# A four-stage graph network with routed experts: streams by graph, attention inside the experts, W1 per tile

### Which function is being tuned?

```python
x = x + gnn0(ln(x), adj)      # agg = adj @ x; h = silu(rmsnorm(agg @ W1 + b1) * w); out = h @ W2 + b2   (H = 512)
x = x + moe0(ln(x))           # 8 experts, top 2 by x @ Wg + bg: gelu(x @ W1[e] + b1[e]) @ W2[e] + b2[e]   (H = 512)
x = x + gat1(ln(x), adj)      # Xp = x @ W_a; A = Xp Xp^T, normed by its rows; leaky, mask, softmax; att @ x + bias; elu
x = x + moe1(ln(x))           # 16 experts, top 2: relu(x @ w1[e] + b1[e]) @ w2[e] + b2[e]                (F = 256)
                              # moe1 ends with a layer norm of x + moe, times gamma, plus beta
```

### What does the change do?

- The first GNN layer, the attention and the last norm become one stream for each graph, with each part's place in the order given by a table of lags, in units of a step of the plan.
- `Plan` holds fixed times. The attention of the graphs of one chunk of the first routed layer is placed among the expert tiles of the next chunk; the first two chunks of the second routed layer are placed among what is left of the attention and its expert tiles.
- The chunks are 20, 20, 24 in the first layer and 20, 20, 12, 12 in the second.
- W1 of an expert is fetched from DRAM for each row tile, on ScalarE's DMA queue, into a ring of 4; the copy out of the shared buffer is gone. Each layer has W2, b1 and b2 of its own.
- A row tile's transpose and its output share one of two banks, by parity; before, one bank held all transposes and another all outputs.
- The powers -1/2 of one step (of the norm, of the RMS norm or the magnitudes, of the gate's norm) are one GpSimd instruction; before, each was one.
- DRAM is zeroed from SyncE's queue in pieces during the first layer, instead of three transfers at the start of ScalarE's stream.
- The first expert's rows are gathered into `kept`; the last norm works on pairs of graphs, its scaling on ScalarE.

```diff
-FIRST_CHUNKS = (28, 36)
-SECOND_CHUNKS = (20, 22, 22)
+FIRST_CHUNKS = (20, 20, 24)
+SECOND_CHUNKS = (20, 20, 12, 12)
...
-    def copy_W1(self, eng, copy, layer, n, e):
-        if n >= 2:
-            eng.wait_ge(self.hid_summed, n - 1)
-        copy(self.W1[:, n % 2, 0:layer.F], self.c.W1[:, bass.ds(e * layer.F, layer.F)]).then_inc(self.W1_done, 1)
+    def fetch_W1(self, act, layer, n, e):
+
+        w = n % self.W1_RING
+        if n >= self.W1_RING:
+            act.wait_ge(self.hid_summed, n - self.W1_RING + 1)
+        act.dma_start(self.W1[:, w, 0:layer.F], layer.W1[bass.ds(e * P, P), :]).then_inc(self.W1_in[w], 16)
...
     def tensor_turn(self, pe, n):
         q, _ = self.place[n]
         pe.wait_ge(self.x_in[q % self.RING], (q // self.RING + 1) * 16)
-        if n >= 1:
-            pe.wait_ge(self.xT_done, n)
-        pe.transpose(self.xT_ps[:, 0:P], self.x[:, self.row(n)], self.c.ident[:]).then_inc(self.x_turned, 1)
-        self.turned = n + 1
+        self.wait_bank_read(pe, n % 2)
+        pe.transpose(self.tile_ps[n % 2][:, 0:P], self.x[:, self.row(n)], self.c.ident[:]).then_inc(self.x_turned, 1)
+        self.bank_read[n % 2] = (self.xT_done, n + 1)
...
         @block.scalar
         def _(act):
-            for dram in scratch["x_rows"]:
-                act.dma_start(dram.rearrange("(p r) d -> p r d", p=P),
-                              c.zero_row[:].unsqueeze(1).to_broadcast([P, dram.shape[0] // P, D])).then_inc(zeroed, 16)
...
-        for chunk in first:
-            graphs += chunk.T // 2
-            gated = self.mlp[graphs - 1 + DA + 1]
-            scattered, worked = self.chunk(chunk, gated, scattered, worked, 2.05)
...
-        self.attention = Clock(worked + 1.0, (B, 5.8), (DC + 1, 4.0))
...
+        b0, b1, b2 = first
+        self.mlp = Clock(-4.0, (33, 6.9), (7, 4.5))
...
+        self.scatter = {b0.number: Clock(148.0, (40, 1.75)), b1.number: Clock(219.0, (40, 1.35)),
+                        b2.number: Clock(275.0, (48, 1.28))}
+        self.experts = {b0.number: self.tiles(b0, 234.0, 2.0), b1.number: self.tiles(b1, 334.0, 3.0),
+                        b2.number: self.tiles(b2, 482.0, 2.9)}
+        self.gather = {b0.number: Clock(338.0, (10, 7.5)), b1.number: Clock(487.0, (10, 8.0)),
+                       b2.number: Clock(650.0, (12, 8.0))}
+        self.attention = {b0.number: Clock(340.0, (11, 8.8), (6, 6.0)), b1.number: Clock(490.0, (11, 8.8), (6, 6.0)),
+                          b2.number: Clock(652.0, (13, 8.5), (6, 6.0))}
```

More of the change, by code:

```diff
@@ L367, in pool @@
[L367 to L393, removed]
@@ new lines, with power, powered, wait_square_free @@
+    PLACE = dict(x=0, rms=2, gate=4)
+    def power(self, buf, of, n):
+        k = self.PLACE[of]
+        return buf[:, (n + self.POW_OF[of]) % 2, k:k + 2]
+    def powered(self, of, n):
+        return n + self.POW_OF[of]
+    def wait_square_free(self, eng, of, n):
+        if self.powered(of, n) > 2:
+            eng.wait_ge(self.powers_done, self.powered(of, n) - 2)
+    def sync(self, sp, clock, n):
+        yield clock[n + self.lag["load"]]
+        if n >= 2:
+            sp.wait_ge(self.stats_done, n - 1)
+        sp.dma_start(tiles(self.xs, n, 2), token_rows(self.x_dram, n, 2)).then_inc(self.x_in[n % 2], 16)
+        if n >= 2:
+            sp.wait_ge(self.adj_turned, n - 1)
+        sp.dma_start(self.adj[:, n % 2], self.adj_rows[n]).then_inc(self.adj_in[n % 2], 16)
@@ L395, in tensor_hidden, with pool @@
+    def pool(self, pool, clock, n):
+        yield clock[n + self.lag["x_b2"]]
+        pool.wait_ge(self.x_in[n % 2], (n // 2 + 1) * 16)
+        if n >= 2:
+            pool.wait_ge(self.x_done, n - 1)
+        pool.tensor_tensor(self.x_b2[:, n % 2], tiles(self.xs, n, 2), self.c.a_b2[:], ALU.add
+                           ).then_inc(self.x_b2_done, 1)
     def tensor_hidden(self, pe, n, k):
-        if n is None:
-            return
+        pe.wait_ge(self.aggT_done, n + 1)
         if n >= 1:
@@ L609, in __init__, with graphs @@
         self.y_dram = y_dram[0:self.NT * P, :]
+    def graphs(self):
+        return range(self.first // 2, (self.first + self.T) // 2)
     def loads(self):
@@ L950, in wait_stored, with wait_bank_read @@
             eng.wait_ge(self.y_out[b], 16 * -(-(stored - b) // self.RING))
+    def wait_bank_read(self, pe, k):
+        if self.bank_read[k] is not None:
+            pe.wait_ge(*self.bank_read[k])
     def tensor_turn(self, pe, n):
@@ L1232, in __init__, with allocate, power, powered @@
         self.x_done = sem("c_x_done")
-    def at(self, s, part):
-        n = s - self.lag[part]
-        return n if 0 <= n < self.B else None
+        self.x_read = self.out_read = None
+        self.power_at = {}
+        index = 0
+        for chunk in first.chunks:
+            start, count = chunk.first // 2, chunk.T // 2
+            for s in range(1, count + self.POW_OF["gate"]):
+                for of, lag in self.POW_OF.items():
+                    if 0 <= s - lag < count:
+                        self.power_at[of, start + s - lag] = index
+                index += 1
+    def allocate(self, own_sb):
+        U = 2
+        self.adj = own_sb("c_adj", [P, 3, 512])
+        self.xT = own_sb("c_xT", [P, U, 256])
+        self.xpT = own_sb("c_xpT", [P, U, 256])
+        self.junk = own_sb("c_junk", [P, 512], BF16)
+        self.score = own_sb("c_score", [P, U, 512])
+        self.rowmax = own_sb("c_rowmax", [P, U, 2])
+        self.neg_max = own_sb("c_neg_max", [P, U, 2])
+        self.e = own_sb("c_e", [P, U, 512])
+        self.eT = own_sb("c_eT", [P, U, 512])
+        self.e_sum = own_sb("c_e_sum", [P, U, 2])
+        self.inv_sum = own_sb("c_inv_sum", [P, U, 2])
+        self.h = own_sb("c_h", [P, U, 256])
+        self.h_exp = own_sb("c_h_exp", [P, U, 256])
+        self.W_a = own_sb("c_W_a", [P, P])
+        self.bias = own_sb("c_bias", [P, D])
+    def power(self, buf, of, n):
+        k = self.PLACE[of]
+        return buf[:, self.power_at[of, n] % 2, k:k + 2]
+    def powered(self, of, n):
+        return self.power_at[of, n] + 1
+    def wait_square_free(self, eng, of, n):
+        if self.powered(of, n) > 2:
+            eng.wait_ge(self.powers_done, self.powered(of, n) - 2)
     def sync_weights(self, sp):
+        sp.wait_ge(self.gate.gate_done, self.B)
         sp.dma_start(self.W_a[:], self.w["L1_gnn_W_a"]).then_inc(self.w_in[0], 16)
@@ new lines, in sync, with pool_gather @@
+    def sync(self, sp, clock, first, n):
+        yield clock[n - first + self.lag["adj_load"]]
+        if n == 0:
+            sp.wait_ge(self.gate.gate_done, self.B)
+        if n >= 3:
+            sp.wait_ge(self.masked_done, n - 2)
+        sp.dma_start(self.adj[:, n % 3].rearrange("p (h m) -> p h m", h=2), self.adj_rows[n]
+                     ).then_inc(self.adj_in[n % 3], 16)
+    def pool_gather(self, pool, chunk, clock):
+        first = chunk.first // 2
+        for n in range(first, first + chunk.T // 2):
+            for m in range(4):
+                t, k = m // 2, m % 2
+                yield clock[n - first + 0.25 * m]
+                if n == first and m == 0:
+                    self.experts.wait_stored(pool, chunk)
+                if n >= self.RING and m == 0:
+                    pool.wait_ge(self.moe_done, n - self.RING + 1)
+                rows = self.kept[:, 2 * n + t] if k == 0 else self.y[:, n % self.RING, t]
+                pool.indirect_dma_start(rows, None, chunk.y_dram, bass.IndirectOffsetOnAxis(
+                    ap=self.first.slot[:, 2 * n + t, k:k + 1], axis=0)).then_inc(self.y_in[n % self.RING], 16)
@@ new lines, in pool_powers @@
+    def pool_powers(self, pool, chunk, clock):
+        first, count = chunk.first // 2, chunk.T // 2
+        for s in range(1, count + self.POW_OF["gate"]):
+            yield clock[s + self.POW]
+            graph = {of: first + s - lag for of, lag in self.POW_OF.items() if 0 <= s - lag < count}
+            over = {of: max(n - 1, first) for of, n in graph.items()}
+            if "x" in graph:
+                pool.wait_ge(self.var_eps_done, graph["x"] + 1)
+                if over["x"] > 0:
+                    pool.wait_ge(self.neg_mean_done, over["x"])
+                    pool.wait_ge(self.xln_done, over["x"])
+            if "mag" in graph:
+                pool.wait_ge(self.sumsq_done, graph["mag"] + 1)
+                if over["mag"] > 0:
+                    pool.wait_ge(self.mag_spread, over["mag"])
+                    pool.wait_ge(self.neg_max_done, over["mag"])
+                    pool.wait_ge(self.exp_done, over["mag"])
+            if "gate" in graph:
+                pool.wait_ge(self.gate.var_eps_done, self.layer.base + graph["gate"] + 1)
+                if over["gate"] > 0:
+                    pool.wait_ge(self.gate.xln_done, self.layer.base + over["gate"])
+            k = [self.PLACE[of] for of in graph]
+            own = slice(min(k), max(k) + 2)
+            index = self.power_at[next(iter(graph.items()))]
```

(182 more changed lines are left out.)

1400 lines of the change are left out of this document (568 added, 832 removed).

### What did one profiled run look like?

How to read it: one execution, slowest core, us unless ns; L and a number is a source line. 1 busy time by engine, 2 the same in 40 slices (tenths; PEclk the granted TensorE clock), 3 DMA queues, 4 the chain that set the end, 5 groups by cost and what they waited for, 6 DMA issues and landing times.

```text
span 1319.7 us, 25399 instructions
## 1 busy us (share of the span) xinstructions
PE 961.4 (73%) x6489; PEld 863.4 (65%) x6489; DVE 766.8 (58%) x3102; ACT 617.4 (47%) x1899; POOL 695.7 (53%) x783
## 2 busy tenths in 40 slices
PE   2399998984799989999557666767777666798400
PEld 1299997873799988889445555656666665677400
DVE  2177777763544445555268778776444344557654
ACT  0134444332465646556357776765554334466300
POOL 1034333788377234443368851782472777356674
PEclk9599998886799989999667888996998778899755
DMA  6963221211243233332732211221242434345322
GB/s 160 320 196 86 61 59 39 67 51 43 76 124 121 75 89 89 88 86 75 170 120 69 69 53 33 74 75 46 82 128 64 118 112 121 106 125 147 96 65 52
DMA packets 187050, 126.34 MB, mean 96 GB/s; under 512 B 26400, under 2 KB 177056, under 8 KB 186784
## 3 DMA queue, kind: packets, MB, share of 16 engines
q1 hardware_dynamic: 144752, 77.96, 21.0%
q0 software_dynamic: 16384, 33.59, 8.8%
q10 hardware_dynamic: 25776, 13.17, 3.4%
HBM read 69.87 MB, written 54.79 MB: 94 GB/s over the span
## 4 chain that ended last, share of the span: by engine, by line
PE 46%; POOL 16%; issue 14%; DVE 9%; ACT 6%; ACTq 3%; DMA 2%; SPq 2%; DVEq 1%; POOLq 0%
PE bank L975 16%; PE bank L966 12%; POOL x_rows L1064 6%; POOL l_y L1564 5%; PE bank L448 4%; PE bank L401 3%; ACTq L1824 3%; PE bank L957 2%; PE bank L426 2%; POOL m_y L1112 1%; ACT c_e L1400 1%; PE bank L230 1%; ACT kept L238 1%; POOL l_rstd L1574 1%; ACT c_junk L1362 1%
## 5 line engine op out<-in xcount | busy, mean ns | idle before, releaser
L975 PE MATMUL bank<-experts_W,e_hidT 128*128 x1828 | 287.9, 295 | 81.6 <-DVE e_y L1041 36.5
L1019 ACT ACTIVATE e_hidT<-bank,experts_b 128x128 f32<-128x128 f32 x914 | 269.3, 365 | 125.5 <-PE bank L966 124.5
L975 PEld LDWEIGHTS bank<-experts_W,e_hidT 128*128 128x128 f32 x1828 | 241.5, 200 | 114.7 <-issue 114.3
L966 PE MATMUL bank<-e_xT,e_W 128*128 128x128 f32 x1828 | 272.6, 287 | 0.6 <-DVE r_hit L799 0.6
L966 PEld LDWEIGHTS bank<-e_xT,e_W 128*128 128x128 f32 x1828 | 245.4, 203 | 0.8 <-DVE r_hit L799 0.8
L1041 DVE TENSOR_TENSOR e_y<-bank,experts_b 128x128 f32<-128x128 f32 x315 | 91.6, 291 | 198.3 <-PE bank L975 192.3
L1112 POOL DMA_INDIRECT m_y<-y_rows,b_slot x128 | 127.9, 999 | 80.2 <-DMA y_rows<-e_y 47.0
L1564 POOL DMA_INDIRECT l_y<-y_rows,d_slot x128 | 126.2, 986 | 62.0 <-issue 34.9
L1064 POOL DMA_INDIRECT x_rows<-kept,d_slot x128 | 129.2, 1009 | 49.7 <-issue 34.2
L1064 POOL DMA_INDIRECT x_rows<-kept,b_slot x128 | 124.7, 974 | 56.6 <-issue 37.3
L1000 ACT COPY e_W<-experts_W 128x256 f32 x173 | 69.6, 404 | 148.5 <-PE bank L966 138.5
(11 more groups left out here) (167 smaller groups left out, 1762.7 us busy)
## 6 DMA issues: line engine op xcount, KB each, us to landing
e_x<-x_rows SPq DMA_DIRECT2D x155, 128.0 KB
y_rows<-e_y SPq DMA_DIRECT2D x155, 128.0 KB, 1.8
a_adj<-in_adj SPq DMA_DIRECT2D x32, 256.0 KB, 3.0
c_adj<-in_adj SPq DMA_DIRECT2D x32, 256.0 KB, 2.7
x_rows<-zero_row ACTq DMA_DIRECT2D x1, 5056.0 KB, 36.6
xs<-in_x SPq DMA_DIRECT2D x32, 128.0 KB, 2.2
experts_W<-in_L_ffn_W SPq DMA_DIRECT2D x16, 256.0 KB, 4.4
experts_W<-in_L_ffn_w SPq DMA_DIRECT2D x16, 256.0 KB, 6.4
```

The source lines that it names most:

```text
L966: mm = pe.matmul(self.hidT_ps[n % 2][:, P * k:P * k + P], self.W1[:, n % 2, P * k:P * k + P], self.xT[:, n % 2], start=True, stop=True)
L975: mm = pe.matmul(self.y_ps[:, 0:D], self.hidT[:, n % 2, P * k:P * k + P], self.c.W2[:, bass.ds(e * (layer.K * D) + k * D, D)], start=(k == 0),
L1019: op = act.activation(self.hidT[:, n % 2, P * k:P * k + P], self.hidT_ps[n % 2][:, P * k:P * k + P], ACT.Gelu if layer.gelu else ACT.Relu, ...
```

### How long did it take before?

| | before |
|---|---|
| median time (3 runs) | 1320.12 us (1318.42 to 1324.62) |
| profiled execution: time, span | 1321.43 us, 1319.7 us |
| busy: TensorE, VectorE, ScalarE, GpSimd | 961.4, 766.8, 617.4, 695.7 us |
| mean granted TensorE clock | 0.867 |
| DMA | 126.34 MB, 96 GB/s in the mean |

### Faster or slower?

Slower: a run takes 6.5% more time than it did.

The changed kernel takes 1409.04 us (1400.48 to 1411.95, 4 runs) against 1321.28 us of the kernel before in the same comparison: a ratio of 1.0653, 95% interval 1.0596 to 1.0709. The prediction was 1075 us.

The account below looks back on a forecast made before the run. TensorE was taken to bound single stages, not the whole (busy 961.4 of 1319.7 us). 1320 - 30 - 40 - 95 - 40 - 60 + 35 = 1090 us, with higher clock elsewhere 1075; 1000 to 1170 in 8 of 10 cases.

Parts of the forecast that it names:

- The start, 70 us to be won: Before the experts: zeroing on SyncE's queue saves about 30 us, a first chunk of 20 tiles, scattered earlier, about 40.
- Expert tiles between the pieces of the attention fill TensorE's gaps and raise its clock, 95 us to be won: First experts and attention, 620 to 920 us: woven tiles fill most of 99 us of TensorE gaps, saving about 95 us.
- The end, 40 and 60 us to be won: Last chunk of 12 tiles, not 22: about 40 us less gathering; shorter routing and scatter before it, some 60 us more.
- 22 more row tiles, 35 us: Expert stages: smaller chunks pad more, so 22 more row tiles cost some 35 us.
- W1 from DRAM takes work from VectorE and ScalarE: Expert weights: fetching W1 from DRAM adds transfers but takes copies from VectorE and ScalarE; no size given.
- The higher clock elsewhere, 15 us: Rest of the kernel: a higher TensorE clock brings the sum of 1090 us down to 1075.
- The strongest way to the other side: Fixed order: one late W1 or ScalarE wait stops attention and experts; 1 us more per row tile, about 1410; slower: 0.07.

### Why was the prediction wrong?

The main cause of the slower time is that the change weaves the first experts, which use Gelu, with the attention, which uses Exp twice for each graph, on one ScalarE. The two functions stand in different tables, so ScalarE loads a table 82 times at 1283 ns, 105 us, where the kernel before has 7 loads. With Relu in place of Gelu, and nothing else changed, the kernel took 1325.01 us in place of 1409.04, level with the kernel before within 0.5%; with the two Exp put side by side in ScalarE's order, which leaves 58 loads, 1374.38 us. The Trainium skill has the rule, on its page "ScalarE: Activation LUTs", section "Table sets: the hidden batching unit": group the calls by table set, because each switch is a load. This trace agrees, with four loads in a step of 16.7 us.

The loads explain why the kernel is slower than before, but not why it is so far from the forecast: they are 84 of the 334 us between 1075 and 1409. Smaller causes that runs show are the place of the last norm in the order, 38 us, and the issuing of W1 by ScalarE, 16. The steps of the prediction, one by one:

- *The start, 70 us to be won.* The sum is right: the first expert output comes at 269.2 us in place of 344.6, 75 us earlier. How the gain is made up was not tested by a run; the traces show it a little otherwise than forecast. The output matmuls of the first GNN layer begin at 36.0 us in place of 70.6 and end at 258.1 in place of 305.1, so 47 us come with the end of the first layer. The first chunk's scatter ends at 237.6 in place of 330.1, ahead of the layer's end and no longer behind it; as the experts have to wait for both, only 28 of these 92 us count.
- *Expert tiles between the pieces of the attention fill TensorE's gaps and raise its clock, 95 us to be won.* This is the step that failed, and it failed twice. It read TensorE's idle time and put what the other engines do in the woven stretch at nothing. First, from the first expert output to the end of the second layer's first chunk the kernel takes 788.7 us in place of 676.8, and 708.7 with Relu for Gelu: 80 us are the table loads, and with them TensorE's clock in the first woven stretch was 0.85 in place of 0.93. Second, the gaps were not filled even without the loads: TensorE was idle 153 of 709 us, against 138 of 677 before, at a clock of 0.90 in both. TensorE's waits there are spread over pieces of the attention and of the experts on ScalarE, VectorE and GpSimd, none above 23.9 us in all; with the longest of them, for a joint power on GpSimd, split in three, the time went from 1325.01 to 1329.15 us. That a fixed order lets TensorE stand before a piece that is not ready, while expert tiles behind it could run, fits this but was not tested; neither were the shared banks. What keeps the gaps is open.
- *The end, 40 and 60 us to be won.* The first is of the right kind: after the last expert output 49 us remain, where TensorE had stood still for 80, so 31 us are won. The second, for which the prediction had no row, failed. The sums and norms of one chunk stand in fixed places among the expert tiles of the next, on VectorE and ScalarE, and wait for GpSimd, which alternates gathers with scatters; the second chunk's 55 row tiles take 138 us. With the last norm put behind the last scatter they take 94 us and the kernel 1370.81 us. So the part behind the first chunk grew by 48 us instead of shrinking, and 38 of them are this order.
- *22 more row tiles, 35 us.* Not tested. At the paces of the traces, 2.1 us for seven more in the first layer and 1.8 us for 15 more in the second, an estimate is 15 + 27 = 42 us, so the term was about right; the 15 us are half of the 32 by which the kernel without loads is longer than the one before up to the end of that first chunk.
- *W1 from DRAM takes work from VectorE and ScalarE.* Half right. TensorE waits 5.8 us in all for W1, so the transfers are in time. But ScalarE issues them, at 0.34 us each; from SyncE's queue the kernel took 1393.38 us, 16 less.
- *The higher clock elsewhere, 15 us.* It did not come: the mean granted clock is 0.868, and 0.867 before.
- *The strongest way to the other side: one late W1 or one wait of ScalarE stops attention and experts together, 1410 us.* That the time is almost the measured one is luck: it was 1 us for each of 337 row tiles, a guess, with a chance of 0.07. The half about ScalarE pointed the right way, but table loads were not in it.

With the loads gone the kernel is level with the one before; with the last norm later it gains 38 us. A kernel with both was not run. If the two add, which is not shown, they are 122 of the 334 us. The rest is in the main the 95 us that the weaving did not bring, with 32 more lost in that stretch, and the part behind the second layer's first chunk, 10 us longer than before even with the last norm later.

### What carries over to other kernels?

Before two stages are woven on the engines, write down the functions that each needs on ScalarE: if they stand in different tables, every alternation is a load, and the order has to keep calls of one table together or one stage has to use another function. Idle time on the busiest engine is not yet a gain: here it was as long woven as not, 153 and 138 us, with the loads out of the way. So sum up every engine of the woven stretch, and ask for each gap what the engine waits for and whether the fixed order can put ready work there. And where a fixed order puts a consumer of slow gathers between the pieces of a fast stage, the fast stage is held by the gathers: put the consumer behind, or elsewhere.

### What did the runs show of the hardware?

- A table load took 1283 ns in every group, and little more than that was lost around it: one began at 495.94 us, when the instruction before it had ended at 495.92, and the Exp behind it began at 497.24. The Trainium skill, "ScalarE: Activation LUTs", section "What ACT_TABLE_LOAD costs", adds a drain of about 1380 ns to each switch; this trace does not agree: the 35 loads at the attention's two Exp have 1.5 us of idle time before them all together, and 24 loads less gave 35 us, not 64.
- TensorE's granted clock was lower where TensorE had more gaps. With the attention alone it was 0.66 and 0.52 (TensorE busy 70.75 of 107 and 87.71 of 159 us), with experts alone 0.99 (209.39 of 224 us), woven 0.93 without table loads and 0.85 with them, for the same matmuls; between its two levels, 1.2 and 2.4 GHz, 0.52 is nearly always the lower. The busy share alone does not say it: with the last norm later, TensorE was busy 69.26 of 94 us and had 0.99, while in the changed kernel it was busy 180.03 of 240 and had 0.86.
- On GpSimd one power over six columns took 1348 ns in the mean, one over four 1023 and one over two 715 (the attention's joint power; 1086 is the mean of its three forms). Before, three powers over two columns took 762, 769 and 736 ns. Joining three saves GpSimd 40% of that time; with the three apart again, the kernel without table loads took 4 us more.
